# Decoder: the four weighings of a batch in one block behind its fourth turn

**Profile.** How to read it: one execution, slowest core, us unless ns; L and a number is a source line. 1 busy time by engine, 2 the same in 40 slices (tenths; PEclk the granted TensorE clock), 3 DMA queues, 4 the chain that set the end, 5 groups by cost and what they waited for, 6 DMA issues and landing times. The chain is left out here.

```text
span 1315.8 us, 32052 instructions
## 1 busy us (share of the span) xinstructions
PE 1143.2 (87%) x10205; PEld 823.3 (63%) x10205; DVE 1019.5 (77%) x3185; ACT 865.7 (66%) x2543; POOL 553.1 (42%) x831
## 2 busy tenths in 40 slices
PE   3888899999999998984499979999999979998796
PEld 2556667667676766543266655565556557777796
DVE  4677988989898988886588858988898865666365
ACT  2787888888888888662266626776767644543464
POOL 2232333454535352425200056565555212556277
PEclk9998999999999999997699989999999999999898
DMA  6200000000001000001222222113000000001673
GB/s 232 98 16 7 13 18 18 24 27 20 29 20 32 10 26 11 20 13 43 65 82 81 82 57 91 39 26 99 24 25 14 1 3 1 18 19 46 176 209 90
DMA packets 71492, 63.30 MB, mean 48 GB/s; under 512 B 10510, under 2 KB 61586, under 8 KB 70816
## 3 DMA queue, kind: packets, MB, share of 16 engines
q1 hardware_dynamic: 62768, 45.27, 12.0%
q0 software_dynamic: 6400, 12.63, 3.2%
q10 hardware_dynamic: 2160, 3.34, 0.8%
HBM read 44.84 MB, written 16.88 MB: 47 GB/s over the span
## 5 line engine op out<-in xcount | busy, mean ns | idle before, releaser
L824 PE MATMUL e_bank_turned<-c_matrices,e_probs 128*128 128x128 f32 x1024 | 161.5, 281 | 24.5 <-ACT e_probs_t L1015 22.5
L1015 ACT ACTIVATE e_probs_t<-e_bank_turned 128x512 f32<-128x512 f32 x256 | 154.8, 605 | 41.8 <-PE e_bank_turned L824 40.8
L754 POOL TENSOR_TENSOR e_rstd<-e_var_eps,c_minus_half 128x1 f32<-128x1 f32 x128 | 70.8, 566 | 217.9 <-DVE e_var_eps L1110 217.6
L824 PEld LDWEIGHTS e_bank_turned<-c_matrices,e_probs 128*128 128x128 f32 x1024 | 113.3, 142 | 66.2 <-issue 61.0
L1211 DVE TENSOR_REDUCE e_neg_max<-e_bank_scores 128x4 f32<-128x512 f32 x160 | 109.5, 685 | 36.0 <-PE e_bank_scores L875 35.3
L1036 ACT ACTIVATE e_probs<-e_scores,e_neg_max 128x128 f32<-128x128 f32 x384 | 124.2, 417 | 5.5 <-DVE e_neg_max L1242 4.9
L1869 ACT ACTIVATE d_probs_t<-d_bank_turned 128x512 f32<-128x512 f32 x128 | 78.7, 615 | 60.4 <-PE d_bank_turned L1740 60.4
L1031 ACT ACTIVATE e_probs<-e_scores 128x512 f32<-128x512 f32 x128 | 81.3, 635 | 33.1 <-DVE e_scores L1239 32.6
L757 POOL TENSOR_TENSOR e_k_by_place<-e_q_k_k,c_matrices 128x512 f32<-128x512 f32 x64 | 66.5, 1039 | 77.9 <-DVE e_q_k_k L1251 71.6
L834 PE MATMUL e_bank_mix<-e_probs_t,e_values 128*32 128x128 f32 x2048 | 81.1, 280 | 19.6 <-ACT e_probs_t L1015 19.6
L1239 DVE TENSOR_TENSOR e_scores<-e_bank_scores,e_neg_max 128x512 f32<-128x512 f32 x128 | 88.1, 689 | 3.0
(11 more groups left out here) (329 smaller groups left out, 3267.0 us busy)
## 6 DMA issues: line engine op xcount, KB each, us to landing
streamed<-in_s_up SPq DMA_DIRECT2D x36, 258.0 KB, 3.2
sorted_rows<-scratch_sorted SPq DMA_DIRECT2D x72, 64.0 KB, 1.8
scratch_expert_out<-m_y SPq DMA_DIRECT2D x72, 64.0 KB, 1.5
sorted_rows<-scratch_sorted SPq DMA_DIRECT2D x40, 65.0 KB, 2.8
e_xT<-in_xT SPq DMA_DIRECT2D x32, 64.0 KB, 1.9
e_x_in<-in_x SPq DMA_DIRECT2D x32, 64.0 KB, 2.2
e_ctxT<-in_ctxT SPq DMA_DIRECT2D x32, 64.0 KB, 1.9
up<-in_m_wgv SPq DMA_DIRECT2D x1, 2048.0 KB, 7.5
```

Source lines behind the costliest of these rows:

```text
L754: nc.gpsimd.tensor_tensor(rstd[slot][:], ve[slot][:], c["minus_half"][:, 0:1], ALU.pow).then_inc(rstd_ready[kind], 1)
L824: last = nc.tensor.transpose(turned_bank[:, j * P:(j + 1) * P], pr[k % 3][:, j, :], c["ident"][:])
L1015: nc.scalar.activation(pt[k % 4][:], turned_bank[:], ACT.Copy).then_inc(probs_t_ready, 1)
```

**Timings so far.**

- time, median of 3 runs: 1314.94 us (1314.83 to 1315.38)
- span of the profiled execution: 1315.8 us
- busy share of the span: PE 87%, DVE 77%, ACT 66%, POOL 42%
- weighings of the decoder (L1752): first starts at 792.2, last at 1065.0 us
- busy in the 35 us from 900 us: PE 33.49, DVE 31.02, ACT 24.54, POOL 20.92 us
- granted TensorE clock there: 1.00
- ACT waited for a turn (L1740), 830 to 1050 us: 50.5 us, 51 times
- DVE waited for the transposes back (L1825), same stretch: 22.4 us, 26 times
- PE waited for the turned mix of ACT (L1858), same stretch: 4.5 us, 24 times
- PE waited for the copy of a turn (L1869), same stretch: 4.8 us, 25 times

**Reference program.**

```python
Q, K, V = (qkv[:, :, 0], qkv[:, :, 1], qkv[:, :, 2])
Q = apply_rope(Q)
K = apply_rope(K)
attn = jnp.einsum('bqhd,bkhd->bhqk', Q, K) * scale
attn = jnp.where(causal, attn, jnp.asarray(NEG_INF, attn.dtype))
attn = jax.nn.softmax(attn, axis=-1)
out = jnp.einsum('bhqk,bkhd->bqhd', attn, V).reshape(B, S, dim)
return out @ w_proj + b_proj
```

**Change tried.** The four weighings of a batch, which stood one per tick two ticks behind their unit, are issued together in the tick in which the fourth one stood before, ahead of the same turn. The ring of turned probabilities grows from two tiles to four, and the semaphore `mixed` counts batches instead of units.

```diff
--- before.py
+++ after.py
@@ -1627,7 +1627,7 @@
         halves, qk, k_place, va = (tiles("halves", [P, G, P]), tiles("q_k_rotated", [P, 2, P]), tiles("k_by_place", [P, G, P]),
                                    tiles("values", [P, HEADS, VC], 4))
         nmax, sc, pr, pt = (tiles("neg_max", [P, G], 4), tiles("scores", [P, G, P], 4), tiles("probs", [P, G, P], 3),
-                            tiles("probs_t", [P, G * P]))
+                            tiles("probs_t", [P, G * P], 4))
         ot, rs, mix, mixT = tiles("mix_t", [P, G * P]), tiles("rsum", [P, HEADS]), tiles("mix", [P, P]), tiles("mixT", [P, P])
         sub5, x5 = tiles("sub5", [P, P]), tiles("x5", [P, P])
         stats, mv = tiles("stats", [P, 6], 4), tiles("mean_var", [P, 2], 8)
@@ -1740,17 +1740,16 @@
                     last = nc.tensor.transpose(turned_bank[:, j * P:(j + 1) * P], pr[u % 3][:, j, :], c["ident"][:])
                 last.then_inc(probs_turned, 1)
 
-            def weigh(u):
-
-                b, g = divmod(u, G)
-                pe.wait_ge(probs_t_ready, u + 1)
-                if g == 0:
-                    pe.wait_ge(v_ready, b + 1)
-                    if b:
-                        pe.wait_ge(mix_copied, b)
-                for j in range(G):
-                    last = nc.tensor.matmul(mix_bank[32 * j:32 * j + VC, g * P:(g + 1) * P], lhsT=va[b % 4][:, G * g + j, :],
-                                            rhs=pt[u % 2][:, j * P:(j + 1) * P], start=True, stop=True)
+            def weigh_block(b):
+
+                pe.wait_ge(probs_t_ready, G * b + G)
+                pe.wait_ge(v_ready, b + 1)
+                if b:
+                    pe.wait_ge(mix_copied, b)
+                for g in range(G):
+                    for j in range(G):
+                        last = nc.tensor.matmul(mix_bank[32 * j:32 * j + VC, g * P:(g + 1) * P], lhsT=va[b % 4][:, G * g + j, :],
+                                                rhs=pt[g][:, j * P:(j + 1) * P], start=True, stop=True)
                 last.then_inc(mixed, 1)
 
             pe.wait_ge(buffers_set, 2)
@@ -1766,12 +1765,10 @@
                 if g == 2 and 0 <= b < BATCH - 1:
                     for bank in (0, 1):
                         mask(b + 1, bank)
-                if g == 1 and 2 <= tick < UNITS_ALL + 2:
-                    weigh(tick - 2)
+                if g == 1 and 1 <= b <= BATCH:
+                    weigh_block(b - 1)
                 if 1 <= tick <= UNITS_ALL:
                     turn(tick - 1)
-                if g != 1 and 2 <= tick < UNITS_ALL + 2:
-                    weigh(tick - 2)
                 if (n := due(tick, -8)) is not None:
                     pe.wait_ge(x4T_ready, n + 1)
                     if n >= 4:
@@ -1836,7 +1833,7 @@
             act.wait_ge(buffers_set, 2)
             for tick in TICKS:
                 if (b := due(tick, 6)) is not None:
-                    act.wait_ge(mixed, G * b + G)
+                    act.wait_ge(mixed, b + 1)
                     nc.scalar.activation(ot[b % 2][:], mix_bank[:], ACT.Copy).then_inc(mix_copied, 1)
                 if 0 <= tick < UNITS_ALL:
                     b, g = divmod(tick, G)
@@ -1866,7 +1863,7 @@
                     nc.scalar.activation(xT_all[:, :, b], act_bank[:, 0:P], ACT.Copy).then_inc(x5T_ready, 1)
                 if 1 <= tick <= UNITS_ALL:
                     act.wait_ge(probs_turned, tick)
-                    nc.scalar.activation(pt[(tick - 1) % 2][:], turned_bank[:], ACT.Copy).then_inc(probs_t_ready, 1)
+                    nc.scalar.activation(pt[(tick - 1) % 4][:], turned_bank[:], ACT.Copy).then_inc(probs_t_ready, 1)
             act.wait_ge(x5T_ready, BATCH)
 
         @block.vector
```

**Predicted.** It took three queues tied in one decoder cycle, TensorE tightest (33.49 of 35 us busy). Per batch 0.66 us lost less 0.35 gained is 0.3 us longer, about 9 us over 31 periods: 1323.5 us, range 1310 to 1328.

**Effect.** Run time stayed within half a per cent, up by 0.35%.

After the change the kernel takes 1320.5 us (median of 13 runs, 1318.1 to 1324.24); the kernel before, run beside it, takes 1316.2 us (median of 13, 1313.91 to 1319.04). The ratio is 1.0035, 95% interval 1.0023 to 1.0046: slower by about a third of a per cent, 1316.2 x 0.0035 = 4.6 us.

The account below looks back on a forecast made before the run.

Parts of the forecast that it names:

- The block costs 0.66 us: Sixteen-matmul block ahead of the turn ScalarE waits for: 1.01 us against one weighing's 0.35, adding 0.66 us per batch.
- The weighing of the third tick: Stood in front of the transpose that waits for mixT anyway (idle 0.19 us); its removal was to give nothing.
- The weighing of the fourth tick: Stands before the transposes back; its removal was to bring scaling and q/k projection about 0.35 us earlier.
- The weighing of the next tick: Only filled the wait for VectorE's scaling of the mix; its removal was to give nothing more.
- The rival: TensorE's total work sets the decoder's period: 32 x 0.39 = 12 us go, 1302.5 us; chance of over 0.2% faster 0.22.
- The deeper ring frees nothing: Ring of turned probabilities: claimed to free nothing, as no weighing waits long for its copy.
- The waits of VectorE shrink: In the decoder, VectorE's waits were to shrink, which helps nothing as it isn't the limit; no size given.

**Why the prediction was right, and its size about twice the measured one.**

The prediction said 1323.5 us from 1314.94, 0.65% slower; measured is 0.35% slower. The direction, its cause and the range (1310 to 1328) held; the gap is about half of the forecast one. Its sum was 0.66 us lost per batch at the block less 0.35 us gained ahead of the transposes back, over 31 periods.

**Main cause.** The block of sixteen matmuls stands ahead of the turn of the next batch's first unit, for which ScalarE waits, and that turn is on the path that sets the batch's period. The block holds TensorE's queue for 1.01 us where one weighing held it for 0.35, so the turn comes 0.66 us later, and ScalarE's idle time ahead of its copy rises from 0.33 to 0.98 us; the removed weighings give back 0.50 us elsewhere on the path; the period goes from 8.74 to 8.89 us, and 31 x 0.15 = 4.7 us is the 0.35%. Shown by moving the block behind that turn, with the same matmuls in the same group: the period is 8.33 us and the kernel takes 1302.01 us, 0.989 of before (0.9871 to 0.9909). Its ring had to grow to eight tiles for that; no engine waits on a semaphore for a free tile of it in either kernel, but no run has the longer ring alone.

**The block costs 0.66 us: right.** The encoder's rows gave 1.01 us for sixteen such matmuls before anything was built, and 1.01 was measured. Blocks of eight and twelve matmuls, built with the other weighings left at their old places, held the queue for 0.57 and 0.79 us: 0.35 for the first weighing, 0.22 for each further one.

**The weighing of the third tick (the first unit's) gives nothing: right.** It fills TensorE's wait for mixT, the transposed mix that ScalarE copies. Removed, that wait grows from 0.19 to 0.54 us; put back alone, with the other three in the block, the period falls from 8.89 to 8.67 us (block shorter by 0.22, nothing paid at the old place) and the kernel is 0.9981 of before (0.9965 to 0.9997).

**The weighing of the fourth tick (the second unit's) gives 0.35 us, as scaling and q/k projection come that much earlier: mis-sized, it costs 0.51, and 0.50 came back.** This is the step that failed. I took a weighing's cost as the 0.35 us from its start to the start of what follows, in place of how much earlier the work behind comes without it. The weighing writes 32 output rows per matmul, and its neighbours 128. From the turn to the transposes back it was 847.68 - 846.57 = 1.11 us with the weighing between and 844.38 - 843.78 = 0.60 without. The turn ahead takes 0.58 us from its start to a weighing's and 0.49 to an ordinary transpose's; the transpose behind takes 0.17 us behind a weighing and 0.11 behind a turn. So about 0.16 us of its cost was booked on its neighbours. The rows of weight loads have 0.17 us of idle between a turn and a lone weighing and 0.20 behind the weighing, and none is listed where a transpose follows a turn. Put back alone at that place, with the other three in the block, it cost 0.51 us again: period 9.18 us, the kernel 1329.86 us, ratio 1.009 (1.0067 to 1.0114). The page "TensorEngine Tiling (Array Packing)" of the Trainium skill (Key Properties) says that changing the tiling mode, not just the tile, drains the engine; the gaps of 0.17 us ahead of a weighing's loads and of 0.20 behind them agree with it. The page states no duration for it; the numbers here are the trace's, and no run shows that such a drain is what fills the gaps. With 0.50 for 0.35 my sum is 0.66 - 0.50 = 0.16 us and 5 us.

**The weighing of the next tick (the third unit's) gives nothing more: right for the place, wrong as a statement of what it is worth.** It stands in the shadow of VectorE's scaling, for which the q/k projection waits. Removed with the fourth tick's weighing kept, it gave nothing: the kernel in which the fourth tick's weighing alone stands at its old place has 8.74 + 2 x 0.22 = 9.18 us per batch, the block's growth and no gain, and from its scores to the q/k projection it takes 3.55 us, before 3.54. But the reverse holds too. With the fourth tick's weighing moved and this one kept, the scaled mix lay ready at 891.12 us and the q/k projection started at 891.65, 0.53 later, where a plain hand-over takes 0.15; only 0.12 us was gained and the kernel took 1320.22 us, 1.0027 of before (1.0015 to 1.0039). The two are worth 0.50 us together; alone, the fourth tick's is worth 0.12 and this one nothing: two waits end there almost at once.

**The rival, that TensorE's total work sets the period and 0.39 us of it per batch go away (1302.5 us): wrong.** TensorE's modelled busy time fell by 20 us and the time rose. Its wait for mixT and for the copies of its turns rose from 9.3 to 24.9 us in 220 us of the decoder. Two kernels with a block of twelve matmuls and one lone weighing each, one at the place with slack and one at the place without, take 1313.53 and 1329.86 us. The kernel with the block behind the turn does take 1302.01 us, but with the same work on TensorE as the changed one: the turn comes earlier, the work isn't less.

**The deeper ring frees nothing: right.** Its part is to let the weighings wait. It isn't the cost either: the kernel with the first unit's weighing put back has the same ring and the same semaphore, and takes 1313.53 us.

**The waits of VectorE shrink: right only in part.** In 220 us its wait for the transposes back fell from 22.4 to 10.3 us, and its wait for the scores rose from 1.5 to 11.3.

**What to carry to other kernels.**

Gathering small work into a block saves on the block, but where it lands can count for more: put it behind the instruction that another engine waits for, not ahead of it (here 1302.0 against 1320.5 us), and give the ring the tiles that this takes. Price a removed instruction as the change in the distance between its two neighbours, since part of its cost may be booked on them, and price two removals together where two waits end almost at once. A queue that shows 33.49 of 35 us busy need not be limited by its total work: here the period was set by a closed path that runs through it and the engines around it.

**What the runs showed of the hardware that I had not expected.**

A lone group of four 32-column matmuls, between a turn and a full-width transpose, costs 0.51 us of the queue, of which only 0.35 lies between its own start and the next; in a block each further group of four adds 0.22. The granted clock was 1.00 in the stretches that these are read from, so it isn't a matter of the clock.
